# Attention and mixture of experts in one kernel: expert weights loaded in twelve parts, two small stages moved, and the causal mask added by 64x64 matmuls

**Profiler page.** One profiled execution on the slowest core, in us unless ns is written; L12 is line 12 of the kernel. 1 busy time (PEld: TensorE's weight loads), 2 busy tenths in 40 slices (PEclk: granted clock), 3 DMA queues, 4 the chain that ended last, 5 costly groups with the idle time before them and its releaser, 6 DMA issues. The chain is left out here.

```text
span 605.8 us, 15671 instructions
## 1 busy us (share of the span) xinstructions
PE 504.9 (83%) x4582; PEld 384.6 (63%) x4583; DVE 427.2 (71%) x1147; ACT 311.6 (51%) x667; POOL 300.3 (50%) x511
## 2 busy tenths in 40 slices
PE   3575899999999999999888669789999999999900
PEld 2343466666666666666554336479999999999900
DVE  4343578888888888888542468748888887888815
ACT  2103466666666656665456417226666666666600
POOL 5414234777677776766353443313444444443445
PEclk9998899999999999999788989969999999999965
DMA  8119211222222222222110039402222222122157
GB/s 235 57 55 343 62 56 61 73 77 70 69 73 76 81 78 70 83 73 73 38 35 23 27 138 401 85 11 53 55 56 56 54 54 54 52 56 60 34 173 243
DMA packets 43235, 53.35 MB, mean 88 GB/s; under 512 B 7489, under 2 KB 35206, under 8 KB 42800
## 3 DMA queue, kind: packets, MB, share of 16 engines
q1 hardware_dynamic: 32992, 36.24, 18.8%
q0 software_dynamic: 4960, 13.82, 7.1%
q10 hardware_dynamic: 5232, 2.63, 1.5%
HBM read 26.04 MB, written 12.14 MB: 63 GB/s over the span
## 5 line engine op out<-in xcount | busy, mean ns | idle before, releaser
L790 DVE TENSOR_REDUCE m<-mx 128x6 f32<-128x768 f32 x128 | 122.1, 954 | 59.0 <-PE mx L1142 55.2
L620 ACT ACTIVATE prob<-st 128x768 f32<-128x768 f32 x128 | 103.7, 810 | 106.4 <-PE st L1146 101.3
L579 POOL DMA_INDIRECT ydram<-yo,xr x75 | 74.0, 987 | 107.9 <-ACT yo L747 105.0
L1135 PE MATMUL st<-qk 26*128 26x256 f32 (+1 forms) x512 | 58.5, 302 | 27.9 <-ACT prob L620 10.3
L1135 PEld LDWEIGHTS st<-qk 26*128 26x128 f32 x512 | 41.5, 190 | 57.7 <-issue 23.7
L1139 PE MATMUL mx<-qk 24*128 24x128 f32 (+1 forms) x512 | 67.4, 343 | 10.0 <-DMA qk<-hl 5.2
L482 POOL DMA_INDIRECT routed<-pay,pos_i x64 | 65.2, 1018 | 17.8 <-issue 15.6
L736 ACT ACTIVATE gl<-fgl 128x384 f32<-128x384 f32 x75 | 39.3, 525 | 51.8 <-DVE fgl L1058 51.8
L1381 PE MATMUL pv<-we,actT 128*128 x450 | 62.4, 275 | 1.2 <-ACT actT L740 1.2
L1381 PEld LDWEIGHTS pv<-we,actT 128*128 128x128 f32 x450 | 60.5, 191 | 1.7 <-issue 1.7
L1164 PE MATMUL pv<-prob,vaug 128*18 128x256 f32 (+1 forms) x1024 | 55.9, 337 | 0.0
(11 more groups left out here) (165 smaller groups left out, 1192.8 us busy)
## 6 DMA issues: line engine op xcount, KB each, us to landing
qk<-hl SPq DMA_DIRECT2D x192, 64.0 KB
xr<-routed SPq DMA_DIRECT2D x77, 65.0 KB, 1.8
we<-in_we POOLq DMA_DIRECT2D x1, 4608.0 KB, 16.9
be_row<-in_be SPq DMA_DIRECT2D x1, 4608.0 KB, 20.2
be_row<-ydram SPq DMA_DIRECT2D x16, 256.0 KB, 3.4
we<-in_we SPq DMA_DIRECT2D x1, 2304.0 KB, 9.4
x2T_all<-x2T SPq DMA_DIRECT2D x16, 128.0 KB, 2.4
out<-be_row ACTq DMA_DIRECT2D x8, 256.0 KB, 3.5
```

Source lines behind the costliest of these rows:

```text
L579: gp.indirect_dma_start(out=ydram, out_offset=bass.IndirectOffsetOnAxis(ap=xr[:, k, D:D + 1].bitcast(U32), axis=0), in_=yo[:, k, :], in_of ...
L620: sc.activation(prob[:, c % 4], st[:, :, 0:PCOLS], ACT.Exp).then_inc(sem("exp"), 1)
L790: ve.tensor_reduce(m3[:, c // 4, first:first + 2, :], mx[:, :, 0:3 * P].rearrange("p b (k c) -> p b k c", k=3), AX.X, ALU.max, negate=True ...
L1135: mm(st[:, jj, cols], qk[rows, p, g, 1, keys], qk[rows, p, g, 0, kb * P:S], start=(kb == 0), stop=False)
```

**Starting point.**

| stretch (us) | what runs | PE busy | DVE busy | ACT busy | POOL busy | PEclk | GB/s |
|---|---|---|---|---|---|---|---|
| 30 to 60 | first steps, `we1` load | 19.28 | 13.19 | 5.50 | 9.29 | 0.93 | 198 |
| 120 to 180 | steady attention steps | 57.17 | 51.38 | 38.88 | 43.23 | 1.00 | 72 |
| 180 to 240 | steady attention steps | 56.29 | 51.51 | 38.12 | 42.75 | 1.00 | 77 |
| 350 to 360 | table of tiles | 6.05 | 7.28 | 1.80 | 6.34 | 0.98 | 59 |
| 360 to 380 | shared expert, weight split | 16.88 | 15.57 | 11.24 | 5.23 | 0.84 | 398 |
| 380 to 400 | the same | 15.61 | 10.70 | 3.09 | 6.40 | 0.84 | 50 |
| 400 to 540 | expert tiles | 136.39 | 113.29 | 86.69 | 56.37 | 0.99 | 51 |
| 580 to 606 | tail | 0.00 | 10.39 | 0.00 | 12.36 | 0.53 | 242 |

**Reference program.**

```python
# attention: 16 heads of 8, causal
q, k, v = split_heads(x @ Wq.T + bq), ...          # x here is layernorm(x)
q, k = rope(q), rope(k)
scores = where(causal, q @ k.T / sqrt(8), -inf)
attn = exp(scores - max) / (sum(exp(scores - max)) + 1e-8)
x = x + (attn @ v) @ Wo.T + bo
# feed-forward on all 4096 tokens, xf = layernorm(x)
ys = geglu(xf @ Ws1 + bs1) @ Ws2 + bs2             # shared expert, hidden 256
top_val, top_idx = top_k((xf @ Wr + br) / 1.5, 2)  # 12 experts, hidden 384
yr = sum over the two of softmax(top_val) * (geglu(xf @ We1[e] + be1[e]) @ We2[e] + be2[e])
x = x + ys + yr
```

**Patch.** Six edits. `we1` comes in twelve transfers of 393 KB, one at the end of each of GpSimd's steps 1 to 12; the other shared weights stay in step -1. The table's arithmetic on VectorE moves from behind the steps to the end of the step `beyond`, ahead of the two shared-expert products there. The addition of `bs2` to the residual on GpSimd moves from the shared-expert stage to between the first eight sends of the expert tiles. The six parts of the `we1` split are spread as 2, 2, 1, 1 over the shared-expert chunks instead of 2, 2, 2. In the tail the sum of the two expert outputs moves from GpSimd to VectorE, ahead of the addition of the residual. And each mask matmul becomes two, of 64 rows by 64 output columns: the rows are the half of the array that the chunk's two heads use, the two output halves lie in different column halves. The mask constants are stored so that either row half holds both halves of the mask. The mask's operands are unchanged in values. The table arithmetic is moved without alteration, and is cut here:

```diff
@@ -255,11 +256,11 @@
                  (bv_row, io["bv"].partition_broadcast(P)), (bo_row, io["bo"].partition_broadcast(P)),
                  (br_row, io["br"].partition_broadcast(P))]
         large = [(tab_c, io["tab_c"]), (ws1, io["ws1"]), (bs1_col, io["bs1"]), (ws2, io["ws2"]),
-                 (bs2_row, io["bs2"].partition_broadcast(P)), (we1, io["we1"])]
+                 (bs2_row, io["bs2"].partition_broadcast(P))]
         late = [(we2, io["we2"]), (be1_row, io["be1"].partition_broadcast(P)), (be2_row, io["be2"].partition_broadcast(P))]
         FIRST = 16 * len(first)
         CONSTS = 16 * len(small)
-        WEIGHTS = 16 * len(large)
+        WEIGHTS = 16 * (len(large) + E)
 
         x_first, x_rest, first_landed, consts, weights = sem("x_first"), sem("x_rest"), sem("first_landed"), sem("consts"), sem("weights")
 
@@ -330,7 +331,7 @@
         def split_parts(c):
 
             k = c - EARLY - 1
-            return range(2 * k, min(2 * k + 2, PARTS))
+            return range(min(2 * k, k + 2), min(2 * k + 2, k + 3, PARTS))
 
         block = ctx.enter_context(nc.Block())
 
@@ -564,13 +565,17 @@
 
                     for dst, src in large:
                         pool.dma_start(dst[:] if dst.dtype == F32 else dst[:].bitcast(F32), src).then_inc(weights, 16)
+                if isinstance(s, int) and 1 <= s <= E:
+
+                    cols = slice((s - 1) * 2 * FE, s * 2 * FE)
+                    pool.dma_start(we1[:, cols].bitcast(F32), io["we1"][:, cols]).then_inc(weights, 16)
 
             steps(pool, step)
 
 
-            with pool.Fori(0, NFC) as c:
+            def shared_bias(c):
                 wait(pool, sem("ffn_added"), c + 1)
-                v = x1_all[:, bass.ds(c * (FT * D), FT * D)].rearrange("p (t d) -> p t d", t=FT)
+                v = x1_all[:, c * FT * D:(c + 1) * FT * D].rearrange("p (t d) -> p t d", t=FT)
                 gp.tensor_tensor(out=v, in0=v, in1=bs2_row[:].unsqueeze(1).to_broadcast([P, FT, D]), op=ALU.add).then_inc(sem("x1_done"), 1)
 
             def send(t, k):
@@ -580,16 +585,15 @@
                     out=ydram, out_offset=bass.IndirectOffsetOnAxis(ap=xr[:, k, D:D + 1].bitcast(U32), axis=0),
                     in_=yo[:, k, :], in_offset=None, bounds_check=2 * N_TOK - 1, oob_is_err=False).then_inc(sem(f"y_sent{k}"), 16)
 
-            with pool.Fori(0, N_TILES // TURNS) as r:
+            for k in range(TURNS):
+                send(k, k)
+                if k < NFC:
+                    shared_bias(k)
+            with pool.Fori(1, N_TILES // TURNS) as r:
                 for k in range(TURNS):
                     send(r * TURNS + k, k)
             for t in range(N_TILES - N_TILES % TURNS, N_TILES):
                 send(t, t % TURNS)
-
-            for c in range(NFC):
-                pool.wait_ge(sem(f"xr_landed{c}"), 16 * len(range(c, N_TILES + 2, TURNS)) + 32)
-                cols = slice(c * FT * D, (c + 1) * FT * D)
-                gp.tensor_tensor(out=y1[:, cols], in0=y1[:, cols], in1=y2[:, cols], op=ALU.add).then_inc(sem("y_summed"), 1)
 
 
         @block.scalar
@@ -774,6 +778,43 @@
                 wait(dve, sem("ffn_mm"), c + 1)
                 v = x1_all[:, c * (FT * D):(c + 1) * (FT * D)] if isinstance(c, int) else x1_all[:, bass.ds(c * (FT * D), FT * D)]
                 ve.tensor_tensor(out=v, in0=big[:, 0, :], in1=v, op=ALU.add).then_inc(sem("ffn_added"), 1)
+
+            chain = [0]
+
+            def then(i):
+
+                chain[0] += 1
+                i.then_inc(sem("table_chain"), 1)
+                dve.wait_ge(sem("table_chain"), chain[0])
+
+            def table_columns():
+
+                dve.wait_ge(sem("base_ready"), B)
+                low = tab_c[:, 0:E * E].rearrange("p (a b) -> p a b", a=E)
+                region, numbers = tab_c[:, E * E:E * E + E], tab_c[:, E * E + E:E * E + 2 * E]
+                starts = tab_c[:, E * E + 2 * E:E * E + 2 * E + FULL]
+                tidx, tpad = tab_c[:, E * E + 2 * E + FULL:E * E + 2 * E + FULL + 1], tab_c[:, E * E + 2 * E + FULL + 1:E * E + 2 * E + FULL + 2]
+                then(ve.tensor_tensor(out=cnt[:], in0=base[:], in1=region, op=ALU.subtract))
+                then(ve.tensor_copy(cnt_i[:], cnt[:]))
+
+                then(ve.tensor_tensor(out=begun[:], in0=cnt[:].unsqueeze(2).to_broadcast([P, E, FULL]),
...
+                                        op0=ALU.add, op1=ALU.add).then_inc(sem("tcol_ready"), 1)
 
             def step(s, p, stat, early, front, top, core, post, route, send):
                 z, e, n, m, o, d = s + 4, s + 3, s + 2, s + 1, s - 1, s - 2
@@ -961,7 +1002,7 @@
                     dve.wait_ge(consts, CONSTS)
                     ve.tensor_copy(ident_r[:], ident[:])
                     ve.tensor_copy(ident_b[:], ident[:])
-                    ve.tensor_copy(mask_b[:], mask_raw.rearrange("p (a c) -> p a c", a=2).unsqueeze(2).to_broadcast([P, 2, 2, P]))
+                    ve.tensor_copy(mask_b[:], mask_raw.rearrange("p (a c) -> p a c", a=4).unsqueeze(2).to_broadcast([P, 4, 2, P]))
                     ve.tensor_copy(tri_b[:], tri_raw[:]).then_inc(sem("cast_done"), 1)
                     dve.wait_ge(sem("pv_clear"), 1)
                     dve.wait_ge(sem("vaug_init"), 2)
@@ -969,47 +1010,12 @@
                 least(1, top, m)
                 rotary(0, early, e)
                 if beyond(s):
+                    table_columns()
                     for k in range(JS):
                         ffn_act(EARLY, k)
                     ffn_add(EARLY - 1)
 
             steps(dve, step)
...
@@ -1075,8 +1081,10 @@
 
             dve.wait_ge(sem("x1_done"), NFC)
             for c in range(NFC):
+                dve.wait_ge(sem(f"xr_landed{c}"), 16 * len(range(c, N_TILES + 2, TURNS)) + 32)
+                cols = slice(c * FT * D, (c + 1) * FT * D)
+                ve.tensor_tensor(out=y1[:, cols], in0=y1[:, cols], in1=y2[:, cols], op=ALU.add).then_inc(sem("y_summed"), 1)
                 dve.wait_ge(sem("y_summed"), c + 1)
-                cols = slice(c * FT * D, (c + 1) * FT * D)
                 ve.tensor_tensor(out=y1[:, cols], in0=y1[:, cols], in1=x1_all[:, cols], op=ALU.add).then_inc(sem("out_ready"), 1)
 
 
@@ -1113,6 +1121,15 @@
 
                 def corners(bank):
                     return bank.rearrange("p (b c) -> p b c", c=P)[:, 0:3:2, :]
+
+                def masks(banks, pair, kind):
+
+                    rows = slice(pair * HALF_P, (pair + 1) * HALF_P)
+                    for jj in range(2):
+                        for b in range(2):
+                            out = banks[b * HALF_P:(b + 1) * HALF_P, jj, :]
+                            i = mm(corners(out), ident_b[rows, rows], mask_b[rows, kind * 2 + b], start=False, stop=True)
+                    return i
 
                 def scores_and_maxima(c):
 
@@ -1138,13 +1155,9 @@
                             rows = slice(j * HROWS, j * HROWS + KROWS)
                             mm(mx[:, jj, kb * P:kb * P + (kb + 1) * P], qk[rows, pm, g, 0, keys], qk[rows, pm, g, 1, 0:(kb + 1) * P], start=(kb == 0), stop=False)
                     if top:
-                        for jj in range(2):
-                            i = mm(corners(mx[:, jj, :]), ident_b[:], mask_b[:, 1], start=False, stop=True)
-                        i.then_inc(sem("max"), 1)
+                        masks(mx, 1 - pair, 1).then_inc(sem("max"), 1)
                     if core:
-                        for jj in range(2):
-                            i = mm(corners(st[:, jj, :]), ident_b[:], mask_b[:, 0], start=False, stop=True)
-                        i.then_inc(sem("st"), 1)
+                        masks(st, pair, 0).then_inc(sem("st"), 1)
 
                 def values(do, g, seq, buf):
 
@@ -1408,6 +1421,11 @@
     return ((HG * (2 * pair + u) + j) * DK + i).ravel()
 
 
+def by_halves(m):
+
+    return np.tile(m.reshape(2, HALF_P, P).transpose(1, 0, 2).reshape(HALF_P, 2 * P), (2, 1))
+
+
 def constants():
 
     f = np.float32
@@ -1429,7 +1447,7 @@
     tab = np.concatenate([np.tile(shared, (P, 1)), r[:, None], P * r[:, None] - PAD_TILE, np.tile(EBASE ** np.arange(4), (P, 1))], 1).astype(f)
     tok = np.arange(TB)[None, :, None] + r[:, None, None] * NT + np.arange(2)[None, None, :] * N_TOK
     return {
-        "ident": np.eye(P, dtype=f), "rope": rope, "mask": np.concatenate([later, later.T], 1),
+        "ident": np.eye(P, dtype=f), "rope": rope, "mask": np.concatenate([by_halves(later), by_halves(later.T)], 1),
         "tri": (r[:, None] < r[None, :]).astype(f), "iota_e": np.tile(np.arange(E, dtype=f), (P, 1)),
         "ids": tok.reshape(P, -1).astype(f), "base": np.tile(region.astype(f), (P, 1)), "pad_row": pad, "tab_c": tab,
     }
```

More of the change, by code:

```diff
@@ L34 @@
 P = 128
+HALF_P = P // 2
 D = 128
@@ L162, in build @@
         ident_b = asb("ident_b", [P, P], BF16)
-        mask_b = asb("mask_b", [P, 2, 2, P], BF16)
+        mask_b = asb("mask_b", [P, 4, 2, P], BF16)
         tri_b = asb("tri_b", [P, P], BF16)
@@ L189, in build @@
```

(20 more changed lines are left out.)

**Outcome.** The edit cost 4.8% of the run time.

The changed kernel took 640.93 us (median of five runs, 632.06 to 660.23), against 608.08 us before: a ratio of 1.0477 with a 95% interval of 1.0413 to 1.0542. The forecast was 582 us. The others show the same low mean clock (0.845 to 0.901).

A forecast was written before the change was run, and what follows sets the result against it. The prediction saw four stretches with different limits, the attention chunks being a loop between TensorE and exp or the maxima. It summed 608.4 - 8 - 8 - 11 + 1 - 1 = 581.4 us, stated as 582, range 572 to 596.

The forecast's parts named there:

- Masks, 8 us gained: Attention chunks: mx and st masks overlap in opposite row halves, saving 0.06 us in each of some 130 chunks, 8 us.
- Weight load, 8 us gained: Expert-weight load: in twelve parts, TensorE's 8.41 us wait behind it goes, each part being small against a step; 8 us.
- Table and split, 11 us gained: Table moved ahead saves 6 us, weight splits about 1 us in each of three chunks, steadier clock 1 to 2; together 11.
- The clock term: Table and split stretch: with less idle time TensorE's clock should hold, another 1 to 2 us saved.
- bs2 addition, 1 us lost: First eight expert tiles: the moved bs2 additions disturb VectorE there, giving back 1 us.
- Tail, 1 us gained: Tail: work moves to VectorE, whose additions get cheaper alone; 1 us gained.
- The way to a slower kernel that I named: Attention chunks: 64x64 matmuls do not overlap, 0.4 us more per chunk, 52 us, near 634; slower by over 1%: 0.03.

**Why the prediction was wrong.**

The forecast was 582 us, 26 us faster; the kernel takes 641 us, 33 us slower. The main cause is TensorE's clock under the new 64x64 masks. With the old masks put back and everything else changed, the kernel took 607.1 us; with the new masks but one weight transfer 623.7 us; with both put back 606.1 us. In the trace of the changed kernel the mean granted clock between 100 and 320 us is 0.84, against 0.98 before, and from 312 to 384 us it stays at half. The span of that trace is 52.6 us longer than before, where the medians differ by 33: 44.1 us of it lie between the first row maxima and the sixteenth step, 10.0 us in the attention steps behind it. Where the clock is full a step of 8 chunks takes 16.66 us, as before (16.63); the slowest steps at half clock take 27.5 us.

The terms of the forecast, one by one:

- **Masks, 8 us gained: the step that failed.** I forecast that the overlapping masks would take 0.06 us off each chunk, and I never asked what they would do to the clock. The overlap came: the mask of the untransposed scores, whose row maxima VectorE takes (mx), and that of the transposed scores, which go to exp (st), start 0.01 us apart, and exp starts 0.94 us after the scores instead of 1.09. But at full clock a chunk still takes 1.99 us, because the loop passed from exp to the maxima: they start 0.88 us after the scores (0.87 before) and now end last, 0.09 us behind exp and 0.15 us before the next scores. So nothing was gained, and the clock cost 17.6 us without the weight parts (623.7 against 606.1) and 34 us with them (640.9 against 607.1). The clock fell after waits of TensorE of 2.01, 3.12, 1.97 and 2.05 us, for 27, 7, 34 and 72 us, and not after one of 1.44 us. With the old masks it stayed full after a wait of 2.68 us, and fell after waits of 1.99 and 2.01 us for 3.4 and 6.8 us. The first steps, too, ran at half clock until 80 us with the new masks and until 47 us with the old ones.
- **What about the masks does it stays open.** Split by columns alone (128x64) they took 621.2 us, with two falls of 6.8 us in the steady steps: the doubled number does not do it. Split by rows alone (64x128) they took 638.9 us, with full clock from 73 to 315 us; against the old masks the steps up to the sixteenth took 17.1 us more, and the last attention steps, 40.5 us of them at half clock, 13.0 us more. With every 64x64 mask done twice the clock between 100 and 320 us was 0.98 instead of 0.84, and the time 639.1 us although each steady step was 1.70 us longer; over all executions the mean clock was 0.893 to 0.953, against 0.845 to 0.901. This fits a TensorE whose array has too little to do under 64x64 masks, though the queue is recorded as busy as ever (183.4 us of 100 to 300 against 186.3 with the masks doubled). It is not shown.
- **Fewer waits are a rival that no run excludes.** The longer steps of the kernels with row halves and with doubled masks also left one and two waits of over 1.2 us, of at most 1.70, where the changed kernel had five of up to 3.12, so fewer falls may come of fewer waits. The first steps speak for the masks themselves: no weight part is issued there, and they left half clock at 53 us with the masks doubled and at 80 us without. One or two extra full-array matmuls with zero weights between the masks took 733 and 722 us; the traces, of executions of 678 and 713 us, show full clock from 112 to 344 and from 150 to 375 us after a longer start at half, and none shows what slowed the others.
- **The clock is not read from the busy share.** In the changed kernel TensorE is recorded busy 10.00 of 10 us from 320 to 330 us, at a clock of 0.50. The Trainium skill, TensorE: Matmul & The Clock Gate, section What's actually happening, says that "activity releases the throttle"; this stretch shows that an engine recorded as busy need not be released.
- **Weight load, 8 us gained.** The single wait of 8.41 us went: the step that held it took 26.3 us before and, with the old masks put back, 16.5 us. It was given back, which I had ruled out with "each part is small against a step". Each part is issued when the next step's query and key rows are on their way, and TensorE waited 1.4 to 3.1 us behind some of them: five waits of over 1.2 us in twelve steps, against one with the new masks and a single transfer, and two with the old masks and a single transfer. With the old masks, twelve parts or one transfer made 607.1 against 606.1 us: nothing.
- **Table and split, 11 us gained.** The mechanism was right: the addition that took 3.14 us takes 0.31, a pair of splits 3.42 instead of 4.50. But the first expert tile starts 47.1 us after the last count of tokens (403.2 to 450.3) instead of 49.7 (348.2 to 397.9): 2.6 us gained. The clock term was right in kind: in this stretch 8.0 us were at half clock instead of 12.2. What failed is that I looked at the late weights alone, which do land before the tiles, at about 436 us (the last of them are issued by 415 and land up to 21.6 us later). Behind them in SyncE's order come the pad rows and then the first token rows, 28.7 us after the first late transfer (413.8 to 442.5), as before (29.1). TensorE, early, waited 8.05 us for them.
- **bs2 addition, 1 us lost.** It was 3.1 us: the expert tiles took 181.8 us instead of 178.7, and the product on VectorE 990 ns instead of 550 in the first sixteen of them.
- **Tail, 1 us gained.** It was 2.8 us: from the start of the last expert product to the end of the span 26.3 instead of 29.2 us.

The way to a slower kernel that I named had the right size, 634 us, and the wrong mechanism: it assumed masks that do not overlap.

**What to carry to other kernels.**

Work taken from TensorE in a loop that waits for another engine can gain nothing, and lose by the clock: look at the granted clock by stretches, and not at the busy share, in any version that thins out its matmuls. A change that costs nothing at full clock becomes dear when waits of 2 to 3 us can be followed by 7 to 72 us at half clock, as here, so try such edits apart and together: here the masks cost 17.6 us, the split load 1 us, and both 35 us. When a compute chain is shortened, look at the transfers of the same stage in their order of issue: the last of them sets the new start.

**What the runs showed of the hardware.**

- The clock of the changed kernel stayed at half for 72 us, from 312 to 384 us, while TensorE was recorded busy 8.33 to 10.00 of every 10 us from 320 to 380 us.
- The record of the granted clock begins with its first change: it says 1.00 from 30 to 60 us in the changed kernel, although the chunks there last mostly 2.4 to 2.7 us, against 1.99 us at full clock. Durations show that the first steps ran at half until about 80 us, and with the old masks, by durations and record, until 47 us.
- A full-array matmul of 256 columns set between 64x64 ones made a chunk 0.39 us longer at full clock, with 0.20 us idle at the change to it, though its own row says 0.28 us.
- Eight 64x64 matmuls of a chunk, four on the banks of the row maxima and four on those of exp, in opposite row halves, ran from 87.58 to 88.00 us, the maxima starting 0.45 us after the first mask.
